# Column copies shared equally by two engines, list loads in smaller pieces, the segment bank cleared by TensorE, and another end of the last updates

## The edit

Of the 256 column copies of a block VectorE does 128 (before 112) and ScalarE 128 (before 144). Both engines take their list in loads of eight, and VectorE also of four (and one of 16), up to 24 values ahead; before, each load was of 12 to 20 values and stood just before its copies. On VectorE the loads of four stand inside the steps of the node update, in the places where a step waits for the one before (`between`). The memset of the used segment bank on VectorE is replaced by a matmul of zeros on TensorE (`clear_segment`), which starts after ScalarE's copy of the bank. In the last group only the tile that holds edges is added, passed through relu and summed. In the last block the updates of the node tiles come one quarter to three quarters of a block earlier, and for the last three tiles the products with x and the bias are made before the last sum rather than after it.

```diff
@@ -44,16 +44,13 @@
 EPS = 1e-5
 SEGMENTS = 4
 BANK = 512
-COLUMN_TILES = (2, 2)
+COLUMN_TILES = (2,)
+LEAST_TILES = min(COLUMN_TILES)
 MOST_TILES = max(COLUMN_TILES)
 FIRST_COLUMN_TILE = TILES - MOST_TILES
 COLUMNS = MOST_TILES * P
-DVE_CHUNKS = (((16, 12),) * 4,) * 2
-ACT_CHUNKS = (((20, 16),) * 4,) * 2
-FIRST_COLUMN = tuple(COLUMNS - P * tiles for tiles in COLUMN_TILES)
-ACT_FIRST = tuple(FIRST_COLUMN[half] + sum(map(sum, DVE_CHUNKS[half])) for half in range(2))
-DVE_PARTS = tuple(sum(map(len, DVE_CHUNKS[half])) for half in range(2))
-ACT_PARTS = tuple(sum(map(len, ACT_CHUNKS[half])) for half in range(2))
+DVE_COLUMNS = {2: 128, 3: 192}
+AHEAD = 24
 COUNTED = 32
 SUM_LAG = 2
 ZRING = 3
...
+        def tiles_used(group):
+
+            return max(1, tiles_with_edges(group))
...
+        class ColumnList:
+
+            def __init__(self, eng, first, many):
+                self.eng, self.first, self.many = eng, first, many
+                self.values = []
+
+            def begin(self, b):
+                self.b, self.asked = b, 0
+
+            def load(self, count):
+
+                count = min(count, self.many(self.b) - self.asked, AHEAD - len(self.values))
+                if count > 0:
+                    at = self.first(self.b) + self.asked
+                    self.values += register_values(self.eng, column_at[0:1, self.b % 2, at:at + count],
+                                                   COLUMN_BASE, COLUMN_BASE + 4 * (n_nodes - 1))
+                    self.asked += count
+
+            def sixteenth(self, part):
+
+                count = self.many(self.b) // TILES
+                if len(self.values) < count:
+                    self.load(count - len(self.values))
+                to = COLS + (self.b % 2) * COLUMNS + self.first(self.b) + part * count
+                return [(4 * (to + e), self.values.pop(0) - COLUMN_BASE) for e in range(count)]
...
+            columns = ColumnList(mybir.EngineType.Activation, lambda b: first_column(b) + dve_columns_of(b), act_columns_of)
+
+            def copy_columns(part):
+                for to, at in columns.sixteenth(part):
+                    ins = act.activation(x_bytes[:, to:to + 4], x_bytes[:, bass.ds(at, 4)], ACT.Copy)
+                if part % GROUPS == GROUPS - 1:
+                    ins.then_inc(act_columns[columns.b % 2], 1)
...
             def relu(b):
-                slot = (b + 1) % 2
-                at = ACT_FIRST[slot]
                 ahead = has_columns(b + 1)
                 if ahead:
-                    values = load_columns(slot, at, ACT_CHUNKS[slot][0][0])
+                    columns.begin(b + 1)
                 for s in range(GROUPS):
-                    chunks, following = chunks_of(ACT_CHUNKS[slot], s)
-                    for k in range(len(chunks) if ahead else 1):
-                        if ahead:
-                            copy_columns(slot, at, values)
-                            at += chunks[k]
-                        if k == 0:
-
-                            if s == GROUPS - 1 and has_columns(b + 2):
-                                act.wait_ge(columns_in[b % 2], 16 * column_blocks(b + 2))
-                            act.wait_ge(added[GROUPS * (b % 2) + s], b // 2 + 1)
-                            act.activation(msg[:, s, :], msg[:, s, :], ACT.Relu).then_inc(relu_done, 1)
-                        if ahead and k < len(following):
-                            values = load_columns(slot, at, following[k])
+                    if ahead:
+                        copy_columns(GROUPS * s + 0)
+                        columns.load(8)
+                        copy_columns(GROUPS * s + 1)
+                        columns.load(8)
+                    if s == GROUPS - 1 and has_columns(b + 2):
+                        act.wait_ge(columns_in[b % 2], 16 * lists_into(b + 2))
+                    act.wait_ge(added[GROUPS * (b % 2) + s], b // 2 + 1)
+                    used = tiles_used(GROUPS * b + s) * F
+                    act.activation(msg[:, s, 0:used], msg[:, s, 0:used], ACT.Relu).then_inc(relu_done, 1)
+                    if ahead:
+                        columns.load(8)
+                        copy_columns(GROUPS * s + 2)
+                        columns.load(8)
+                        copy_columns(GROUPS * s + 3)
+                        columns.load(8)
+                    if b == NB - 1:
+                        if s == 0:
+                            copy_segment(b - LAG)
+                            square_root(b - LAG - 2, 1)
+                            square_root(b - LAG - 1, 0)
+                        if s == 1:
+                            square_root(b - LAG - 1, 1)
+                            square_root(b - LAG, 0)
+                        continue
...
@@ -686,24 +726,30 @@
             def sum_group(group, s, half, place):
 
                 pe.wait_ge(relu_done, group + 1)
-                for j in range(GROUP):
+                tiles = tiles_used(group)
+                for j in range(tiles):
                     pe.matmul(seg_places[:, bass.ds(place, WINDOW)], msg[:, s, j * F:(j + 1) * F],
-                              onehot[:, half, GROUP * s + j, :], start=False, stop=(j == GROUP - 1), skip_group_check=True)
-                for j in range(GROUP):
+                              onehot[:, half, GROUP * s + j, :], start=False, stop=(j == tiles - 1), skip_group_check=True)
...
+            def clear_segment(t):
+
+                pe.wait_ge(seg_copied, t + 1)
+                pe.matmul(banks[:, seg_bank(t), 0:2 * SEG], nothing[:, 0:P], nothing[:, 0:2 * SEG], start=True, stop=True,
+                          skip_group_check=True)
...
                     if s == 1:
 
                         pe.wait_ge(onehot_ready, b + 1)
                     if s == SUM_LAG:
 
-                        pe.wait_ge(seg_zeroed, max(SEGMENTS, b + SEGMENTS - 2))
+                        pe.wait_ge(seg_zeroed, SEGMENTS)
                     sum_group(group - SUM_LAG, (s - SUM_LAG) % GROUPS, half if s >= SUM_LAG else 1 - half, block_places[s])
                     if s == 1 and b >= LAG + 1:
+                        clear_segment(b - LAG - 1)
                         update_tile(b - LAG - 1)
+                    if s == 2 and b == NB - 1:
+                        update_tile(b - LAG)
 
             for b in range(1, FIRST):
                 run_block(b)
@@ -791,12 +839,22 @@
             for b in range(FIRST, NB):
                 run_block(b)
             last_places = load_places(NS - SUM_LAG, SUM_LAG)
-            for k in range(SUM_LAG):
-                sum_group(NS - SUM_LAG + k, GROUPS - SUM_LAG + k, 1, last_places[k])
-            update_tile(UPDATES - 2)
-            update(UPDATES - 1, [products_of(t)[0] for t in range(REST)],
-                   lambda t: x_all[:, (NB - LAG + t) * NT:(NB - LAG + t + 1) * NT],
-                   lambda t: seg_last[:, t, 0, 0:NT], lambda t: seg_last[:, t, 1, 0:NT])
+            sum_group(NS - 2, GROUPS - 2, 1, last_places[0])
+
+            pe.wait_ge(second_step, SECOND * (UPDATES - 1))
+            for t in range(REST):
+                last = pe.matmul(banks[0:NT, PRODUCTS, t * F:(t + 1) * F], x_all[:, (NB - LAG + t) * NT:(NB - LAG + t + 1) * NT],
+                                 wu[:, 0, :], start=True, stop=True, skip_group_check=True)
+            last.then_inc(own_ready, 1)
+            sum_group(NS - 1, GROUPS - 1, 1, last_places[1])
+
+            pe.wait_ge(roll_done, UPDATES)
+            for t in range(REST):
+                pe.matmul(banks[0:NT, t, F:2 * F], seg_last[:, t, 0, 0:NT], wu[:, 1, :], start=True, stop=True,
+                          skip_group_check=True)
+                last = pe.matmul(banks[0:NT, t, 2 * F:2 * F + 1], seg_last[:, t, 1, 0:NT], ident[:, 0:1], start=True, stop=True,
+                                 skip_group_check=True)
+            last.then_inc(h_ready, 1)
...
-                def moments_of(which):
+                def moments_of(which, between):
 
                     for t in range(tiles):
                         ins = dve.bn_stats(stats[0:NT, which, t, :], r[:, t, :])
                     ins.then_inc(stats_sems[which], 1)
+                    between()
...
+                second_did, second_wait = followed(second_step, SECOND * n)
+
+                def begin(landed, landed_at, between=lambda: None):
                     dve.wait_ge(landed, landed_at)
                     if xb_free is not None:
 
                         dve.wait_ge(third_step, xb_free)
-                    did(dve.tensor_tensor(xb, x_t, each_row(beta_b), ALU.add))
+                    second_did(dve.tensor_tensor(xb, x_t, each_row(beta_b), ALU.add))
+                    between()
+                    dve.wait_ge(*own_made)
+                    if r_free is not None:
+
+                        dve.wait_ge(fourth_step, r_free)
+                    second_did(dve.tensor_tensor(r, own, each_row(bias_upd), ALU.add))
+
```

(181 more changed lines are left out.)

103 lines of the change are left out of this document (44 added, 59 removed).

## What the kernel has to compute

```python
msg_in = jnp.concatenate([x[src], edge_attr], axis=-1)
msg = jax.nn.relu(msg_in @ W_msg + b_msg)
summed = jax.ops.segment_sum(msg, dst, num_segments=n)
counts = jax.ops.segment_sum(jnp.ones((msg.shape[0],), x.dtype), dst, num_segments=n)
mean_msg = summed / jnp.maximum(counts, 1.0)[:, None]
h = jnp.concatenate([x, mean_msg], axis=-1) @ W_upd + b_upd
mu = jnp.mean(h, axis=-1, keepdims=True)
var = jnp.mean(jnp.square(h - mu), axis=-1, keepdims=True)
h = (h - mu) * jax.lax.rsqrt(var + LN_EPS) * gamma + beta
out = _layernorm(x + jax.nn.relu(h + x), axis=-1)
```

## Where the time went without the edit

| what | value |
| --- | --- |
| median of 3 runs | 1875.25 us |
| the profiled execution's own time, its span | 1873.18 us, 1871.3 us |
| busy: PE, DVE, ACT, POOL | 1586.8, 1620.7, 1674.7, 1393.2 us |
| chain that ended last, by engine | ACT 78%, PE 7%, DVE 5%, issue 4% |
| granted TensorE clock, mean | 0.687 of full speed |
| memset of a segment bank, a block (L940) | 0.34 us |
| start of the last gather, of the last store | 1843.76 us, 1867.27 us |

### Profiler output for the unedited kernel

The page is one execution under the profiler, slowest core; times in us unless marked ns, Lnnn a source line. Parts: engine busy times, 40 slices in busy tenths (PEclk is TensorE's granted clock), DMA queues, the critical chain, the costliest instruction groups (busy, mean ns, idle before and its releaser), DMA issues.

```text
span 1871.3 us, 53888 instructions
## 1 busy us (share of the span) xinstructions
PE 1586.8 (85%) x9686; PEld 1491.0 (80%) x9686; DVE 1620.7 (87%) x13212; ACT 1674.7 (89%) x14707; POOL 1393.2 (74%) x1478
## 2 busy tenths in 40 slices
PE   5988988988888988889888888898888888888886
PEld 5887877878787878878787878787887878787875
DVE  4489999988988898898888988988898889988986
ACT  0269999999999999999999999999999999999993
POOL 7777777777777777777777777777777777777773
PEclk8987577576767576675667576767666676767676
DMA  9744344344344344443444343443443443443442
GB/s 289 258 156 133 111 130 133 111 131 132 111 130 134 109 132 120 121 133 116 125 133 121 120 133 111 130 133 111 130 130 112 130 133 109 132 123 119 132 125 55
DMA packets 124543, 244.83 MB, mean 131 GB/s; under 512 B 44504, under 2 KB 83730, under 8 KB 110786
## 3 DMA queue, kind: packets, MB, share of 16 engines
q1 hardware_dynamic: 75337, 141.69, 22.8%
q0 software_dynamic: 46944, 96.24, 18.9%
q10 hardware_dynamic: 1921, 3.43, 0.6%
HBM read 228.12 MB, written 13.12 MB: 129 GB/s over the span
## 4 chain that ended last, share of the span: by engine, by line
ACT 78%; PE 7%; DVE 5%; issue 4%; ACTq 4%; DMA 1%; DVEq 0%; SPq 0%
ACT acc L464 64%; ACT msg L493 10%; ACTq L331 4%; ACT acc L473 2%; DVE acc L1063 2%; PE banks L665 2%; PE banks L690 2%; ACT stdev L454 2%; PE banks L641 1%; DMA acc<-xT 1%; PE banks L667 1%; DVE msg L1103 1%; DVEq L331 0%; PE banks L694 0%; PE banks L652 0%
## 5 line engine op out<-in xcount | busy, mean ns | idle before, releaser
L566 POOL DMA_INDIRECT rows<-y_rows,src_idx x1371 | 1299.5, 948 | 417.8 <-issue 417.8
L464 ACT ACTIVATE acc<-acc 128x4 uint8 x13968 | 1407.8, 190 | 48.2 <-issue 38.7
L1063 DVE COPY acc<-acc 128x4 uint8 x10864 | 878.0, 198 | 42.5 <-issue 36.7
L690 PE MATMUL banks<-acc,msg 128*128 128x48 f32 x3328 | 628.6, 350 | 246.9 <-ACT msg L493 219.2
L690 PEld LDWEIGHTS banks<-acc,msg 128*128 128x128 f32 x3328 | 609.4, 274 | 285.5 <-issue 284.3
L665 PE MATMUL banks<-wm,edge_buf 128*128 128x128 f32 x3328 | 704.9, 368 | 1.0 <-DVE acc L1133 1.0
L665 PEld LDWEIGHTS banks<-wm,edge_buf 128*128 128x128 f32 x3328 | 599.1, 264 | 17.6 <-issue 1.2
L493 ACT ACTIVATE msg<-msg 128x512 f32<-128x512 f32 x416 | 255.8, 615 | 57.7 <-DVE msg L897 33.4
L1103 DVE TENSOR_TENSOR msg<-banks,rows 128x512 f32<-128x512 f32 x404 | 274.6, 680 | 8.7 <-PE banks L665 6.2
L694 PE MATMUL banks<-acc,ones 128*32 128x48 bf16 x1664 | 130.0, 204 | 0.0
L667 PE MATMUL banks<-wm,acc 128*128 128x128 f32 x388 | 106.2, 370 | 0.0
(11 more groups left out here) (91 smaller groups left out, 755.9 us busy)
## 6 DMA issues: line engine op xcount, KB each, us to landing
edge_buf<-edgesT SPq DMA_DIRECT2D x104, 1024.0 KB
rows<-y_rows,src_idx POOLq DMA_INDIRECT x1371
acc<-xT SPq DMA_DIRECT2D x25, 256.0 KB, 5.5
y_rows<-acc SPq DMA_DIRECT2D x25, 256.0 KB, 5.3
xT_buf<-xT SPq DMA_DIRECT2D x102, 60.0 KB
x_buf<-x_rows SPq DMA_DIRECT2D x102, 60.0 KB
out<-out_buf SPq DMA_DIRECT2D x102, 60.0 KB
acc<-columns_of_blocks SPq DMA_DIRECT2D x97, 1.0 KB
```

The source lines that it names most:

```text
L464: ins = act.activation(x_bytes[:, 4 * to:4 * to + 4], x_bytes[:, bass.ds(value - COLUMN_BASE, 4)], ACT.Copy)
L566: pool.indirect_dma_start(into[:, j * F:(j + 1) * F], None, table, bass.IndirectOffsetOnAxis(ap=indices[:, tile:tile + 1].bitcast(U32), ax ...
L690: pe.matmul(seg_places[:, bass.ds(place, WINDOW)], msg[:, s, j * F:(j + 1) * F], onehot[:, half, GROUP * s + j, :], start=False, stop=(j = ...
L1063: ins = dve.tensor_copy(x_bytes[:, 4 * to:4 * to + 4], x_bytes[:, bass.ds(value - COLUMN_BASE, 4)])
```

## Measured

Change in run time: +4.4%.

The changed kernel takes 1959.39 us (median of 4 runs, 1957.67 to 1960.45) against 1876.32 us for the kernel before in the same runs. The ratio is 1.0445, 95% interval 1.0426 to 1.0464: it is 83 us slower. The profiled span went from 1871.3 to 1958.7 us.

The account below looks back on a forecast made before the run. The prediction took GpSimd's gathers, 17.5 us a block, as the limit with VectorE level, so the loop gains nothing; the end saves 6.5 us: 1875.25 - 6.5 = 1868.7, predicted as 1868.5 us, range 1862 to 1884.

Parts of the forecast that it names:

- GpSimd as a floor of 17.5 us a block: In the loop: 14 gathers a block at 0.948 + 0.305 us give 17.5 us, left alone by the change.
- 1.6 us of air per block: In the loop: ScalarE goes from 144 to 128 copies, 1.6 us less per block, and drops out as a limit.
- VectorE's busy time up by 1.0 us a block: In the loop: sixteen more copies add 1.3 us, one memset less saves 0.34 us, net about +1.0 us.
- The smaller loads should hide most of it: In the loop: smaller list loads hide most of VectorE's 1.05 us of idle time on issue per block.
- The rival: In the loop: small loads and 16 more copies put VectorE 0.2 us a block over GpSimd; 1888 us; slower 0.20.
- The end: After the last gather: shorter last sum, freed roll and earlier products start VectorE's last update near 1852.7 us, 6.5 us earlier.
- The first wrong term: At the end: the roll no longer stands behind the update before it, about 2 us saved.
- The second wrong term: At the end: the last sum has one tile instead of four and TensorE's backlog is gone, about 2 us saved.

Follow-up runs that it names:

- the kernel with loads of sixteen: The changed kernel, split 128 and 128 kept, with nine list loads a block on VectorE (seven of 16, two of 8) instead of twenty: 2013.22 us, ratio 1.0696.

## Afterwards

### Why the prediction was wrong

The forecast was 1868.5 us, a little faster; the measured time is 1959.39 us, 4.5% slower. The main cause is the sixteen column copies a block that went from ScalarE to VectorE. In the kernel before that split alone takes the time from 1879.87 to 2001.78 us, and in the kernel after, putting the split of 112 and 144 back (with every list load at a multiple of four values) takes it from 1959.39 to 1872.65 us. VectorE had no room for them: its period went from 17.50 to 18.42 us a block, 89 us over 97 blocks.

- **GpSimd as a floor of 17.5 us a block: right.** ScalarE had most of the chain of waits before, but it was only level with GpSimd. With the old split, and also with most list loads taken out, GpSimd's gathers and issue (nearly all of it the 0.3 us between them) were 92 to 95% of the chain, and the time stopped at 1872 us. Giving ScalarE 1.6 us of air per block could bring nothing.
- **VectorE's busy time up by 1.0 us a block: right.** It rose from 15.70 to 16.70 us, sixteen copies less one memset. One at a time, the copies added 1.25 us in the kernel before, and the memset, put back, 0.38 us in the kernel after.
- **"The smaller loads should hide most of it": this step failed.** VectorE's time without work was 1.80 us a block before and 1.73 after, so 0.07 us was won. Of the 1.80 us the forecast saw 1.05 as waiting on loads, from the waits listed between 240 and 1800 us, and took nearly all of that as won; in the kernel after, such waits add up to 108.4 us over 85 blocks, 1.28 us a block. The twenty loads of four, eight and sixteen only moved the idle time: loads of four, 0.34 us, stood behind update steps of about 0.3 us and now delay the two statistics steps (32.6 + 17.2 us between 240 and 1800 us), and others delay the one-hot (21.4 us) and the copies (37.2 us). In numbers the forecast said 17.54 - 1.05 + 1.0 = 17.5 us plus a rest, and the rest was 0.9: 18.42 us. With the loads cut to the first 24 values the same 128 copies ran at GpSimd's pace, 1872.04 us.
- **The rival was named and priced too low.** It was that the many small loads and the sixteen copies make VectorE the limit, 0.2 us a block over GpSimd, 1888 us; all ways to a slower kernel together had a chance of 0.2. The excess was 0.92 us, 89 us over 97 blocks. The sum had the right shape; a term that can only shrink if every gap is filled should have been bounded by its old size, and that bound, 17.54 + 1.0 = 18.5 us a block, is close to what was measured.
- **The end: 6.5 us forecast, about 4 us measured, and two of its terms were wrong.** The two kernels that run at GpSimd's pace (old split put back; most list loads taken out) took 1872.65 and 1872.04 us, against 1876.28 for the kernel before: 3.6 and 4.2 us less. In their profiled executions the first step of the last update that needs TensorE's sums started at 1858.94 and 1856.30 us, against 1858.99 before; the forecast was 1852.7. The 2.6 us between these two are the gathers': the last one started at 1846.18 in the first and at 1843.4 us in the second (1843.76 before). The update that was moved forward stands ahead of VectorE's last add of four tiles and costs little: with the old split that add starts at 1847.88 us, and the last of its gathered rows landed only at 1847.43.

  The first wrong term is the roll, that is the copy and adds of the last sums on VectorE: it was no longer to stand behind an update, for 2 us. The program still puts one ahead of it. With the old split TensorE was done with the last sum at 1853.59 us and the roll (L1246) began at 1855.31, behind update steps that run from 1853.66 us on: 1.7 us of delay, where it was 2.7 before the change. The second wrong term is TensorE's time, 2 us less for a shorter last sum. From the end of VectorE's last add to the end of the last sum it took 3.3 us (1850.25 to 1853.59) instead of 2.4. The granted clock was 0.50, the level of 1.2 GHz, from 1845 us to the end in both kernels, where before the change it was 1.00 from 1845 to 1850 us, so the eight matmuls of the last full sum take 1.94 us instead of 1.02; and the products that were moved forward (L846, 1.58 us) now stand ahead of the last sum. What brought the clock down is not shown. It was down before TensorE waited for the last full sum: the one ahead of it, started at 1845.02 us, took 1.94 us too.

  The end of the kernel with the old split, a part of VectorE's timeline and of the chain:

```profile
1843.52 0.69 DVE L1172 TENSOR_TENSOR msg<-banks,rows 128x512 f32<-128x512 f32 x1 [1.35 <-DMA rows<-y_rows,src_idx]
1844.13 0.15 DVE L1035 RECIPROCAL rstd<-stdev 120x1 f32<-120x1 f32 x1
...
1847.62 0.35 DVE L1098 TENSOR_SCALAR out_buf<-hid,moments,rstd 120x128 f32<-120x128 f32 x1
1847.88 0.69 DVE L1172 TENSOR_TENSOR msg<-banks,rows 128x512 f32<-128x512 f32 x1
...
1853.66 0.15 DVE L1035 RECIPROCAL rstd<-stdev 120x1 f32<-120x1 f32 x1
...
1855.31 0.47 DVE L1246 COPY acc<-banks 128x336 f32<-128x336 f32 x1
...
1858.94 0.16 DVE L1054 TENSOR_SCALAR inv<-banks 120x3 f32<-120x3 f32 x1 [2.27 <-PE banks L855]
```

```profile
1849.37 1.94 PE banks L731 x8
1851.31 0.27 PE banks L735 x4
1851.58 1.58 PE banks L846 x6
```

The same step with most list loads taken out:

```profile
1856.30 0.16 DVE L1059 TENSOR_SCALAR inv<-banks 120x3 f32<-120x3 f32 x1 [2.28 <-PE banks L860]
```

- **What the forecast priced too low: the memset.** It was counted with its own 0.34 us. Put back into the changed kernel it costs 44.5 us, 0.44 us each time. Without this part of the change the kernel would be at 2003.88 us.

Why a load can leave the engine idle at all: the Trainium skill, "Perfetto Trace Analysis", section "DVE / Act Engine Instruction", says that the sequencer decodes and pushes each instruction into a queue ahead of the engine and is then free for the next. The trace agrees: in the kernel with loads of sixteen (1.10 us each) one load ran from 907.72 to 908.82 us, the copies ahead of it went on until 908.39, and the next copy began at 908.87. The gap is there because what was queued ahead was shorter than the load.

### What to carry to other kernels

Before work is moved from the engine with most of the chain to another, count for the other one the whole period, its busy time and its gaps, and take a gap as free only if a run has filled it: here VectorE had 15.70 us of work in 17.50 and not one of sixteen more copies fitted. Look also for an engine whose idle time is all its own issue (here GpSimd, 0.3 us between gathers); it sets a floor, whatever the chain of waits says, and a better balance of the others brings nothing. A register load is hidden by the work queued ahead of it, so place it by its own length and not by the count of loads; and let it start at a multiple of four values.

### What the runs showed of the hardware

- The place where a register load starts matters. A load of eight 4-byte list values took 0.54 us on ScalarE where it started at a multiple of four values and 1.75 us two values past one; on VectorE 0.60 and 1.84 us, both in one kernel; a load of four took 0.34 us and, in that kernel, 0.96. The sizes and starts follow from the program; the durations are medians of the trace's loads, taken by their place in the block. The whole kernel took 3723.63 us with such starts and 1872.65 us with the same split and all loads at multiples of four.
- A list load costs about 0.34 us for four values, 0.59 for eight and 1.10 for sixteen on VectorE, so nine large loads a block take little less than twenty small ones. From the list of the loads in the program (one of sixteen, nine of eight, ten of four): 1.10 + 9 x 0.59 + 10 x 0.34 = 9.8 us against 7 x 1.10 + 2 x 0.59 = 8.9 us, an estimate from these durations.
- In a row, copies of 4 bytes per partition cost VectorE 0.080 us each with two loads a block among them (988.6 / 12416), 0.083 with twenty (1034.3 / 12416) and 0.085 with nine large ones (1049.8 / 12416), where the gaps are longest.
- A gather of 128 rows on GpSimd takes 0.95 us, and 0.30 us of issue stand before the next one, in every kernel here, wherever GpSimd waited for no other engine.
